# Second experts: adding scatter into one buffer of residual rows, in place of two planes read back and summed

## The edit

A new buffer `x4_d` takes the residual rows and 1,024 spare rows of zeros. The scatters add to it in the DMA (`compute_op=ALU.add`) instead of writing to planes. Slots without a row now name a spare row. A row's two results come from two experts, so GpSimd waits, at each change of expert, for the last four pairs' scatters to land; for that its 40 turns are unrolled. At the end one plane is loaded, and its rows are already the sum that the norm takes.

```diff
--- before.py
+++ after.py
@@ -60,7 +60,7 @@
 LOWEST = -3.0e38
 
 SEMAPHORES = """
-ld_x0 ld_win ld_kern ld_kern_b ld_kern_c ld_dft ld_mix ld_exp0 ld_attn ld_back0 st_zero st_x1 st_x3 st_out
+ld_x0 ld_win ld_kern ld_kern_b ld_kern_c ld_dft ld_mix ld_exp0 ld_attn ld_back0 st_x1 st_x3 st_x4 st_out
 ld_lists2 lists
 const_pool const_ones const_bf const_set k_skip k_proj k_out
 x_proj z_proj tap0 tap_a tap_b conv_done z_silu x_silu fold eo_t eo_out fwd mult y_done inv v_copy comb gate o_proj
@@ -94,7 +94,7 @@
         x3_d = nc.dram_tensor("x3_d", (N, D), F32).ap()
         list0 = nc.dram_tensor("list0", (E * N, 1), F32).ap()
         back0 = nc.dram_tensor("back0", (N, D), F32).ap()
-        back1 = nc.dram_tensor("back1", (2 * N, D), F32).ap()
+        x4_d = nc.dram_tensor("x4_d", (N + 8 * P, D), F32).ap()
 
 
         ident = sb("ident", [P, P])
@@ -209,8 +209,8 @@
         filing, hot_col, mask4 = places(dft[:], [2, GT, 2, TILES1], [2, GT, TILES1], [2, TILES1])
 
 
-        token_1, slot_no, lane_no, col_no, first_4, share = places(
-            conv[:], [N // P], [E, CT], [2, P], [2, E, CT], [2, TILES1], [TILES1])
+        token_1, slot_no, lane_no, col_no, first_4, share, spare_no = places(
+            conv[:], [N // P], [E, CT], [2, P], [2, E, CT], [2, TILES1], [TILES1], [TILES1])
         stats3, mv3, dev3, rstd3, weights, shift, shift3, norms, diff, lg2 = places(
             v_sb[:], [GB, TB, 6], [GB, TB, 2], [GB, TB], [GB, TB], [2, GT], [GB, TB], [GB, TB],
             [GB, TB, 2], [GT], [GT, E])
@@ -225,8 +225,7 @@
             .rearrange("p (u c d) -> p u c d", u=2, c=HC)
         hid1, = places(folded[:], [2, HC, 2 * P])
         pairT, = places(km_b1[:], [2, 2 * P])
-        back1_sb, = places(zs[:], [2, N // P, D])
-        xsum4, = places(prod[:], [B, TB, D])
+        xsum4, = places(zs[:], [B, TB, D])
         out_sb = back0_sb
         kv_sums = [bank[2 - b][:, 3 * D:3 * D + 1] for b in range(GB)]
         lists4 = [bank[4][:, k * 2 * TILES1:(k + 1) * 2 * TILES1] for k in range(2)]
@@ -342,9 +341,6 @@
                 ("ld_mix", gate0_b, t["gate0_b"].partition_broadcast(P)),
             ):
                 sp.dma_start(dst[:] if not isinstance(dst, bass.AP) else dst, src).then_inc(s[name], 16)
-            sp.wait_ge(s["const_set"], 1)
-            sp.dma_start(back1.rearrange("(t p) d -> p t d", p=P),
-                         zeros[:, :].unsqueeze(1).to_broadcast([P, 2 * N // P, D])).then_inc(s["st_zero"], 16)
             sp.wait_ge(s["k_proj"], PLANES)
             sp.dma_start(b1, t["b1"].partition_broadcast(P)).then_inc(s["ld_exp0"], 16)
             for dst, src in ((wqkv, t["w_qkv"]), (bqkv, t["b_qkv"].partition_broadcast(P)),
@@ -394,9 +390,15 @@
             each(sp, GROUPS, results2)
 
             x3_v = x3_d.rearrange("(t p) d -> p t d", p=P)
+            x4_v = x4_d[0:N, :].rearrange("(t p) d -> p t d", p=P)
+            sp.dma_start(x4_d[N:, :].rearrange("(t p) d -> p t d", p=P),
+                         zeros[:, :].unsqueeze(1).to_broadcast([P, 8, D])).then_inc(s["st_x4"], 16)
             with sp.Fori(0, GROUPS) as i:
                 sp.wait_ge(s["keep3"], (i + 1) * GB)
                 sp.dma_start(x3_v[:, ds(i * GT, GT), :], res[:, ds(i * GT, GT), :]).then_inc(s["st_x3"], 16)
+            for i in range(GROUPS):
+                sp.dma_start(x4_v[:, i * GT:(i + 1) * GT, :], res[:, i * GT:(i + 1) * GT, :]) \
+                    .then_inc(s["st_x4"], 16)
 
             with sp.Fori(1, E // 2) as i:
                 for u in range(2):
@@ -405,12 +407,10 @@
 
             for name, before in SCATTERED4:
                 sp.wait_ge(s[name], before + 32 * TILES1 // 8)
-            back1_v = back1.rearrange("(k t p) d -> p k t d", p=P, k=2)
             out_v = t["out"].rearrange("(t p) d -> p t d", p=P)
             for name, first, last in LOADS4:
-                for k in range(2):
-                    sp.dma_start(back1_sb[:, k, first * TB:last * TB], back1_v[:, k, first * TB:last * TB, :]) \
-                        .then_inc(s[name], 16)
+                sp.dma_start(xsum4[:, first:last], x4_v[:, first * TB:last * TB, :]
+                             .rearrange("p (b t) d -> p b t d", t=TB)).then_inc(s[name], 16)
             for n in range(B):
                 sp.wait_ge(s["ln4"], n + 1)
                 if n == B - 1:
@@ -1162,9 +1162,7 @@
             then(nc.vector.scalar_tensor_tensor(out=first_4[:, 0, :], in0=first_4[:, 0, :], scalar=-1.0,
                                                 in1=second_4[:, 0, :], op0=ALU.add, op1=ALU.add), "first4")
             nc.vector.tensor_copy(read_lists[:], first_4[:, 0, :])
-            then(nc.vector.scalar_tensor_tensor(out=second_4[:, 1, :], in0=mask4[:, 1, :], scalar=float(N),
-                                                in1=first_4[:, 0, :], op0=ALU.mult, op1=ALU.add), "first4")
-            nc.vector.tensor_copy(write_lists[:], second_4[:, 1, :]).then_inc(s["id_lists4"], 1)
+            nc.vector.tensor_tensor(write_lists[:], first_4[:, 0, :], spare_no[:], ALU.min).then_inc(s["id_lists4"], 1)
 
             def turn4(i, q, left):
                 n = i * 4 + q
@@ -1187,23 +1185,15 @@
                 nc.vector.scalar_tensor_tensor(out=shift[:, b, :], in0=mv[:, b, :, 0], scalar=-1.0, in1=rstd[:, b, :],
                                                op0=ALU.mult, op1=ALU.mult).then_inc(s["shift4"], 1)
 
-            def add4(n):
-
-                if n % 2 == 0 and n < B:
-                    v.wait_ge(s["sum4"], n + 1)
-                    at = slice(n * TB, (n + 1) * TB)
-                    nc.vector.tensor_tensor(xsum4[:, n], back1_sb[:, 0, at], res[:, at, :], ALU.add) \
-                        .then_inc(s["res4a"], 1)
-
-            add4(0)
             for n in range(B):
                 b = n % GB
-                v.wait_ge(s[("res4a", "res4b")[n % 2]], n // 2 + 1)
+                for name, first, _ in LOADS4:
+                    if n == first:
+                        v.wait_ge(s[name], 16)
                 for k in range(TB):
                     nc.vector.bn_stats(stats[:, b, k, :], xsum4[:, n, k, :]).then_inc(s["bn1"], 1)
                 if n >= 1:
                     shift4(n - 1)
-                add4(n + 1)
                 v.wait_ge(s["bn1"], (B + n + 1) * TB)
                 for k in range(TB):
                     nc.vector.bn_aggr(mv[:, b, k, :], stats[:, b, k, :]).then_inc(s["aggr1"], 1)
@@ -1567,6 +1557,21 @@
                         in_offset=bass.IndirectOffsetOnAxis(ap=index[:, r, u:u + 1], axis=0),
                         bounds_check=src.shape[0] - 1, oob_is_err=False).then_inc(s[f"gath{tag}" + "ab"[a]], 16)
 
+            def scatter4(n):
+
+                if n % PAIRS == 0 and n:
+                    for m in range(n - 4, n):
+                        name, before = SCATTERED4[m % 4]
+                        g.wait_ge(s[name], before + (m // 4 + 1) * 32)
+                g.wait_ge(s["back4"], n + 1)
+                for u in range(2):
+                    g.wait_ge(s["y4"], n * 2 + u + 1)
+                    apart(g, "passed")
+                    nc.gpsimd.indirect_dma_start(
+                        out=x4_d, out_offset=bass.IndirectOffsetOnAxis(ap=back[:, n % 4, u:u + 1], axis=0),
+                        in_=y[:, n % 4, u, :], in_offset=None, bounds_check=N + 8 * P - 1, oob_is_err=True,
+                        compute_op=ALU.add).then_inc(s[SCATTERED4[n % 4][0]], 16)
+
             def scatter(j, q, dst, tag):
                 buffer, done = (q % 2, f"scat2{'ab'[q % 2]}") if tag == "2" else (q, SCATTERED4[q][0])
                 g.wait_ge(s["back" + tag], j + 1)
@@ -1626,6 +1631,7 @@
                     g.wait_ge(s["hot_col3"], i * 2 + k + 1)
                     file_choice(nc.gpsimd, k, i, "filing3")
 
+            iota(spare_no[:], [[0, TILES1 // 8], [P, 8]], N, 1)
             iota(token_1[:], [[P, N // P]], 1, 1)
             iota(slot_no[:], [[0, E], [P, CT]], 0, 1)
             iota(lane_no[:, 0, :], [[1, P]], 0, 0)
@@ -1636,33 +1642,19 @@
             pipeline3((2, sums2), (1, products3), (-1, filing3), (2, biased))
 
 
-            g.wait_ge(s["st_zero"], 16)
             g.wait_ge(s["st_x3"], 16 * GROUPS)
-
-            def turn4(i, q, left):
-                n = i * 4 + q
-                if left >= 2:
-                    gather(n + 2, q % 2, (q + 2) % 4, x3_d, "4", n + 1)
-                if isinstance(n, int) and n < 2:
-                    return
-                scatter(n - 2, (q - 2) % 4, back1, "4")
 
             for n in range(2):
                 gather(n, n, n, x3_d, "4", 0)
-            blocks(g, TILES1 // 2, 4, turn4)
+            for n in range(TILES1 // 2):
+                if n + 2 < TILES1 // 2:
+                    gather(n + 2, n % 2, (n + 2) % 4, x3_d, "4", n + 1)
+                if n == 2:
+                    g.wait_ge(s["st_x4"], 16 * (GROUPS + 1))
+                if n >= 2:
+                    scatter4(n - 2)
```

(13 more changed lines are left out.)

## The computation

```python
def _moe_forward(x, w_g, c_fc, c_proj):
    xf = x.reshape(N, D)
    logits = xf @ w_g
    topv, topi = jax.lax.top_k(logits, TOP_K)
    ...
    capacity = int(TOP_K * CAP_FACTOR * N / N_EXP)
    ...
    exp_batches = jnp.einsum('nec,nd->ecd', sec_mask, xf)
    h = jax.nn.gelu(jnp.einsum('ecd,edh->ech', exp_batches, c_fc), approximate=False)
    exp_out = jnp.einsum('ech,ehd->ecd', h, c_proj)
    out = jnp.einsum('nec,ecd->nd', cb, exp_out)
    return out.reshape(B, T, D)
...
x = _layernorm(x + _L1_ffn_ref(x, L1_ffn_w_g, L1_ffn_c_fc, L1_ffn_c_proj), axis=-1)
```

## Baseline

| what | value |
|---|---|
| median of 3 runs | 807.48 us (804.61 to 809.7) |
| span of the profiled execution | 798.1 us |
| the profiled execution's own time | not on record |
| busy over the span: PE, DVE, ACT, POOL | 572.4, 330.2, 281.6, 437.2 us |
| gathers on POOL (L1565, both expert layers) | x120, 123.4 us, 1028 ns each |
| scatters on POOL (L1576, both expert layers) | x120, 120.7 us, 1006 ns each |
| zeros to `back1` at the start | 4096.0 KB, 31.8 us to landing |

### Profiler output for the unedited kernel

How to read it: one execution, slowest core, us unless ns; L and a number is a source line. 1 busy time by engine, 2 the same in 40 slices (tenths; PEclk the granted TensorE clock), 3 DMA queues, 4 the chain that set the end, 5 groups by cost and what they waited for, 6 DMA issues and landing times.

```text
span 798.1 us, 11426 instructions
## 1 busy us (share of the span) xinstructions
PE 572.4 (72%) x3042; PEld 441.8 (55%) x3043; DVE 330.2 (41%) x947; ACT 281.6 (35%) x766; POOL 437.2 (55%) x432
## 2 busy tenths in 40 slices
PE   5898989899660069999747667855977777777710
PEld 2647566475550037766536556754866667666710
DVE  2263675856453013333247788861111111111127
ACT  2433543330120024333255766511433333333306
POOL 3154454638251247777653255323677777777755
PEclk9999999899875569999969669666999999999965
DMA  8930000000183111111030000000122212211156
GB/s 334 365 131 1 1 14 14 0 26 1 36 247 7 33 54 45 46 41 38 25 100 1 27 1 27 28 27 20 37 69 58 64 50 73 61 53 43 37 152 178
DMA packets 48123, 51.17 MB, mean 64 GB/s; under 512 B 7406, under 2 KB 41083, under 8 KB 47187
## 3 DMA queue, kind: packets, MB, share of 16 engines
q1 hardware_dynamic: 39330, 38.03, 16.2%
q0 software_dynamic: 8752, 12.65, 5.5%
HBM read 35.41 MB, written 18.50 MB: 68 GB/s over the span
## 4 chain that ended last, share of the span: by engine, by line
PE 26%; issue 12%; DMA 10%; DVE 8%; POOL 6%; ACT 4%; POOLq 1%; ACTq 0%; SPq 0%; DVEq 0%
DMA got<-x_d,index 8%; PE bank L614 5%; PE bank L628 4%; POOL back L1576 3%; PE bank L685 3%; PE bank L749 2%; PE bank L773 2%; PE bank L621 2%; POOL got L1565 2%; PE bank L764 1%; PE bank L782 1%; DVE prod L1123 1%; PE bank L710 1%; PE bank L666 1%; PE bank L700 1%
## 5 line engine op out<-in xcount | busy, mean ns | idle before, releaser
L1565 POOL DMA_INDIRECT got<-x_d,index x120 | 123.4, 1028 | 77.6 <-issue 55.8
L1576 POOL DMA_INDIRECT back<-kspec,back x120 | 120.7, 1006 | 38.8 <-issue 33.2
L1175 DVE TENSOR_SCALAR kspec<-bank,conv 128x128 f32<-128x128 f32 x80 | 28.1, 351 | 186.7 <-PE bank L782 186.7
L782 PE MATMUL bank<-spec,folded 128*128 128x128 f32 x640 | 84.2, 275 | 0.0
L782 PEld LDWEIGHTS bank<-spec,folded 128*128 128x128 f32 x640 | 80.9, 192 | 2.1
L773 PE MATMUL bank<-km_b,spec 128*128 128x256 f32 x320 | 79.4, 393 | 1.1 <-ACT km_b L1426 1.1
L477 PE MATMUL bank<-dft,spec 128*128 128x256 f32 x256 | 62.0, 396 | 9.6 <-POOL spec L1488 9.3
L1432 ACT ACTIVATE folded<-bank 128x512 f32<-128x512 f32 x80 | 47.8, 597 | 58.7 <-PE bank L773 58.7
L773 PEld LDWEIGHTS bank<-km_b,spec 128*128 128x128 f32 x320 | 59.9, 197 | 8.8 <-issue 0.9
L477 PEld LDWEIGHTS bank<-dft,spec 128*128 128x128 f32 x256 | 49.8, 200 | 20.4 <-POOL spec L1488 10.5
L458 PE MATMUL bank<-eo,dft 128*128 128x512 f32 x128 | 57.8, 595 | 2.8 <-DVE conv L842 2.1
(11 more groups left out here) (209 smaller groups left out, 1067.0 us busy)
## 6 DMA issues: line engine op xcount, KB each, us to landing
back<-zeros SPq DMA_DIRECT2D x1, 4096.0 KB, 31.8
x_d<-res SPq DMA_DIRECT2D x7, 512.0 KB, 3.4
zs<-back SPq DMA_DIRECT2D x6, 512.0 KB, 7.5
km_b<-in_kernel_dft SPq DMA_DIRECT2D x3, 768.0 KB, 9.8
res<-in_x SPq DMA_DIRECT2D x1, 2048.0 KB, 20.5
km_b<-in_b SPq DMA_DIRECT2D x1, 2048.0 KB, 12.6
prod<-in_w SPq DMA_DIRECT2D x1, 2048.0 KB, 11.5
dft<-in_w SPq DMA_DIRECT2D x1, 2048.0 KB, 16.5
```

Of the source, the lines that this page charges most:

```text
L782: ins = nc.tensor.matmul(bank[2 + k][:, 0:D], hid1[:, a, c, k * P:(k + 1) * P], proj[:, u, c, :], start=(c == 0), stop=(c == HC - 1))
L1565: nc.gpsimd.indirect_dma_start(out=got[:, a, u, :], out_offset=None, in_=src, in_offset=bass.IndirectOffsetOnAxis(ap=index[:, r, u:u + 1], ...
L1576: nc.gpsimd.indirect_dma_start(out=dst, out_offset=bass.IndirectOffsetOnAxis(ap=back[:, q, u:u + 1], axis=0), in_=y[:, buffer, u, :], in_o ...
```

## Forecast, written ahead of the run

GpSimd was taken to set the pace in the second experts. 4 to 5 us from the turns, less 3 to 4 us of waits, plus 7 us from the tail gave about 8 us gained: 799.5 us, range 789 to 828 us.

## Timing with the edit

Change in run time: +4.8%.

The changed kernel takes 848.1 us (841.78 to 851.92, 4 runs) against 808.59 us before (4 runs): a ratio of 1.0485, 95% interval 1.043 to 1.0539. It is slower by about 39.5 us, outside the predicted range of 789 to 828 us. The execution profiled after is the one of 841.78 us. Ratios are of fast runs alone: one slow run of the kernel before, at 811.63 us, is left out of those under Experiments, so a ratio there can differ a little from that of the two medians.

The account below looks back on a forecast made before the run.

Parts of the forecast that it names:

- What bounds the stage: Second experts: GpSimd sets the pace, busy 152.75 of 200 us plus about 0.30 us gap per instruction; other engines have slack.
- The price of an adding scatter: Second experts' 80 scatters on GpSimd: the sum adds no issue time for adding, though preparing one might take longer.
- the unfavourable case: Adding scatters take GpSimd 0.3 us more on each of 80 issues, 24 us, ending near 823 us; slower by over 1%: 0.30.
- Unrolling the turns: GpSimd's loop in the second experts: 1.03 us per issue nears 0.97 us, about 0.13 us a pair over 32 pairs, 4 us off.
- Waits at the expert changes: GpSimd, seven expert changes: waiting for the pair scattered just before is allowed 0.5 us each, 3 to 4 us in all.
- The tail: End of kernel: one plane loaded and no sums, so ScalarE's last output falls 5 to 8 us earlier; 7 us counted.
- The copy of the residual and the dropped zero store: Before GpSimd's scatters and at the start: the copy should cost nothing, and the dropped store should not be missed.

## Looking back

### Why the prediction was wrong

The main cause of the slowdown is the adding itself: issuing one adding scatter keeps GpSimd busy for 1.60 us, a plain one for 1.00 us, and the second experts issue 80 of them on the engine that sets their pace. In sum they take 128.1 us instead of 80.5 us, 47.6 us more. With the adding taken out of the changed kernel and all else kept, it took 799.59 us instead of 848.1 us. With adding put into the kernel before and nothing else changed, that took 857.23 us instead of 805.76 us. Between the first and the last scatter the adding costs 48.3 us in the one kernel and 48.2 us in the other. Why one adding issue takes longer stays open.

- **What bounds the stage: right.** The forecast read from the windows view that GpSimd is busy or in its issue gap all through the second experts, so that whatever the change does to one indirect DMA counts eighty times. The stretch from first to last scatter grew by 49.6 us, and the 80 scatters alone by 47.6 us.
- **The price of an adding scatter: wrong, and this is the step that failed.** The sum took an adding scatter at a plain one's price, because no row showed an adding one, and kept the difference for the unfavourable case, at 0.3 us each and 24 us in all. It was 0.6 us, 48 us in all. Even that case, 823 us, was short by half of the price, so the range up to 828 us did not hold 848.1 us.
- **Unrolling the turns: wrong.** The forecast laid the 0.97 us of the last scatters, against 1.03 us in the loop, to their being unrolled, and counted 4 us off. With all turns unrolled and plain scatters, a pair still took 5.33 us, against 5.30 us in the loop. The 1.03 us were also only the first scatter of a pair; the second took 0.99 us in the loop. The 0.97 us belong to scatters that follow one another with no gather between: in that unrolled run too the scatters among gathers took 1.03 and 1.00 us, and the last ones 0.98 us.
- **Waits at the expert changes: mis-sized, harmlessly.** 3 to 4 us were allowed for the seven waits; at most 0.15 us was seen, at one of them, where the gap was 0.45 us instead of the ordinary 0.30 us. An adding scatter lands 3.3 us after its issue starts in the median, later than the 2.3 us of a plain one. But the forecast set only the two gather issues, some 2.6 us, against the landing; with the scatter's own issue GpSimd is kept for 4.6 us until the next scatter. The Trainium skill, "DMA: Bandwidth & Descriptors", section "Rules for kernel authors", asks for such a wait: an accumulate reads its destination and writes it later, so another access of the same bytes must wait on the earlier transfer's semaphore. In this case's trace keeping that order cost next to nothing, as other issues filled the time; no run here takes the wait away.
- **The tail: right.** 7 us were counted from loading one plane and dropping the sums. From the last scatter's issue to the end of the span it went from 33.56 to 26.09 us, 7.5 us less, though the last scatter's own issue and landing are longer; between the two kernels with plain scatters it is 8.1 us. VectorE's statistics begin 2.9 us after the first load's issue, as forecast, and ScalarE's first output comes 5.75 us after that issue instead of 13.48 us. A detail missed: from its second batch on, ScalarE took 1.73 us a batch, where the forecast counted 1.93 us.
- **The copy of the residual and the dropped zero store: no cost or gain seen.** The last copy is issued at 530.1 us and the copies land within 6.5 us, long before the first scatter at 567.33 us. The first gather starts at 548.10 us instead of 548.52 us, but that alone says little: two executions of one code up to the first scatter differed by 8 to 11 us there.

That the changed kernel without adding came out at 799.59 us, by the forecast's own 799.5 us, is in part luck and bears out the tail and the bound only. The 4 us of the unrolling and the 3 to 4 us of the waits cancelled, and neither showed up. The kernel before, timed beside it, had a median of 805.76 us, so the gain was 5 to 6 us and not the 8 us of the forecast.

The Trainium skill, "Perfetto Trace Analysis", section "DMA Instruction — SWDGE (GPSIMD)", says that the profiler's end for a GpSimd DMA is when the last descriptor has been generated, and not when the data has moved. This trace agrees that the end is not the landing: the adding scatter's busy time is 1.6 us and its landing comes at 3.3 us. By that reading the 0.6 us go into generating descriptors, the work orders for the DMA engines; no run here looks inside that time.

### What to carry to other kernels

Where GpSimd issues indirect DMAs back to back, price a change by its issue time multiplied by their count, before counting what it saves elsewhere: here 0.6 us on 80 issues outweighed a tail that was 7.5 us shorter. An operation that no row of the profile shows should not enter the sum at the price of its nearest relative; a few of them in an otherwise unchanged kernel would have given the price, as the very first adding scatter already took 1.64 us. And a difference of a few hundredths of a microsecond between two places in a trace may lie in what surrounds the instruction, not in how the code was written.

### What the runs showed of the hardware

An adding scatter of 128 rows cost 0.595 us more of GpSimd's time than a plain one, and 0.520 us more with half the rows; half the bytes made hardly a difference (0.578 us). So most of it was paid for each transfer. Drawn as a line through 64 and 128 rows, the extra would be about 0.45 us without any rows, an estimate from two points; what GpSimd does in that time stays open.

The GpSimd queue sent each adding scatter as one packet a row (128, or 64 with half the rows), where a plain one took 16, by the queue's packet counts. With the adding put into the kernel before, where the DMA leaves slots without a row out, the count was the same 17,712 as in the changed kernel, though fewer bytes moved (12.66 against 13.75 MB). That the packets cause the longer issue was not shown, and that half of them took off only 0.075 us speaks against it as the whole cause. Gathers issued between adding scatters also took a little longer: 1.060 us in the mean of 70, against 1.035 us in the changed kernel with plain scatters and 1.027 us in the kernel before.
